# Reordering GpSimd's work in a state-space mixer's step, and moving the mean square behind the first head's scores

### What is the reference?

```python
xc = silu(causal_conv(x_ssm, conv_w_x)); Bc = silu(causal_conv(Bm, conv_w_b)); Cc = silu(causal_conv(Cm, conv_w_c))
decay = exp(dt * A); dtx = dt[..., None] * xc
def step(h, inp):
    dec_t, dtx_t, B_t, C_t = inp
    h = dec_t[..., None, None] * h + dtx_t[..., None] * B_t[:, :, None, :]
    return h, einsum('bhpn,bhn->bhp', h, C_t)
y = scan(step, h0, ...)
y = y * rsqrt(mean(y * y, axis=-1) + 1e-06) * silu(z)
out = y.reshape(B, T, H * P) @ Wout.T
```

### Which lines change?

In TensorE's program mean_square moves from ahead of both heads' scores to between them. In GpSimd's program the order of a step was newton, decay, differences, dtx2, causal, Sdl, scaled. It becomes decay, newton, dtx2, differences, Sdl, causal, scaled; in a pair's first step, which has no decay and no Sdl, it becomes newton, dtx2, differences, scaled, causal; in its last step decay, newton, differences, scaled, causal. In the first step a wait for the pair's tables stands ahead of dtx2.

```diff
@@ TensorE, step
-                if not first(it, u, c):
-                    mean_square(g, (c - 1) % CH)
                 for h in range(2):
+                    if h and not first(it, u, c):
+                        mean_square(g, (c - 1) % CH)
                     if h and c == 0 and u and todo:
                         n, i = todo.pop(0)
                         _, slot, used = order(it, n)
@@ GpSimd, step
             def step(it, p, u, c, more):
                 g = p * CH + c
                 prev = not first(it, u, c)
+                if c > 0:
+                    decay(p, u, c)
                 if prev:
                     newton(g)
-                if c > 0:
-                    decay(p, u, c)
                 if c < CH - 1:
-                    differences(p, u, c + 1)
-                    wait(pool, s.diff_sub, g + 2)
+                    if c == 0:
+                        wait(pool, s.pair_tabs, p + 1)
                     wait(pool, s.dtx_done, g + 1)
                     pool.tensor_tensor(dtx2[:, :, :, :], dtx[:, :, :, :], spread(tab_of(u, 1, c)), ALU.mult)\
                         .then_inc(s.dtx2_done, 1)
-                    causal(c + 1)
+                    differences(p, u, c + 1)
+                    wait(pool, s.diff_sub, g + 2)
                     if c > 0:
                         wait(pool, s.S_done, p * (CH - 1) + c)
                         pool.tensor_tensor(Sdl[:, :, :, :], S[:, :, :, :], spread(tab_of(u, 2, c)), ALU.mult)\
                             .then_inc(s.sdl_done, 1)
+                    elif prev:
+                        scaled(g, 1 - u, CH - 1)
+                    causal(c + 1)
+                    if c > 0:
+                        scaled(g, u, c - 1)
                 elif more:
                     differences(p + 1, 1 - u, 0)
                     wait(pool, s.diff_sub, g + 2)
-                if prev:
-                    scaled(g, u if c else 1 - u, (c - 1) % CH)
+                if c == CH - 1:
+                    scaled(g, u, c - 1)
                 if c == CH - 1 and more:
                     causal(0)
```

### What did one profiled run look like?

One profiled execution on the slowest core, in us unless ns is written; L12 is line 12 of the kernel. 1 busy time (PEld: TensorE's weight loads), 2 busy tenths in 40 slices (PEclk: granted clock), 3 DMA queues, 4 the chain that ended last, 5 costly groups with the idle time before them and its releaser, 6 DMA issues. The chain is left out here.

```text
span 2106.2 us, 32957 instructions
## 1 busy us (share of the span) xinstructions
PE 1841.4 (87%) x11624; PEld 1480.9 (70%) x11624; DVE 1370.7 (65%) x2041; ACT 1062.6 (50%) x1800; POOL 822.7 (39%) x818
## 2 busy tenths in 40 slices
PE   6888998998998998998989987478897989898997
PEld 5666777777777777777777766366675667676765
DVE  4657777877877777687777762377764555545553
ACT  2446656666656666566566562111104644545462
POOL 3015445545444545444455355110002443434341
PEclk9889999999999999999999997679997999999999
DMA  4102222233232233232222222500001000000000
GB/s 126 44 16 63 79 84 74 76 85 81 63 86 82 66 80 84 66 85 71 82 73 80 65 76 61 191 0 1 0 0 37 1 1 12 1 10 0 11 1 11
DMA packets 175482, 111.85 MB, mean 53 GB/s; under 512 B 8720, under 2 KB 172208, under 8 KB 175024
## 3 DMA queue, kind: packets, MB, share of 16 engines
q1 hardware_dynamic: 175344, 109.91, 18.8%
HBM read 107.00 MB, written 2.88 MB: 52 GB/s over the span
## 5 line engine op out<-in xcount | busy, mean ns | idle before, releaser
L828 DVE SCALAR_TENSOR_TENSOR conv<-piece,w,conv 128x1022 f32<-128x1022 f32 (+2 forms) x480 | 612.3, 1278 | 161.1 <-ACT conv L726 149.6
L77 PE MATMUL piece<-xnT_hi,w_hi 128*128 128x512 f32 x768 | 326.5, 425 | 9.8 <-DVE conv L828 8.5
L79 PE MATMUL piece<-xnT_hi,w_lo 128*128 128x512 f32 x768 | 308.1, 401 | 0.0
L78 PE MATMUL piece<-xnT_lo,w_hi 128*128 128x512 f32 x768 | 307.8, 401 | 0.0
L1899 DVE TENSOR_REDUCE at_nm<-at_S 128x1 f32<-128x128 f32 (+3 forms) x256 | 119.5, 486 | 190.5 <-PE at_S L1691 189.9
L959 POOL TENSOR_TENSOR rn<-r 128x128 f32<-128x128 f32 x64 | 25.7, 402 | 517.1 <-ACT r L746 517.1
L726 ACT ACTIVATE conv<-piece,w 128x1024 f32<-128x1024 f32 x160 | 177.6, 1110 | 93.4 <-PE piece L79 93.4
L737 ACT ACTIVATE conv<-conv 128x1024 f32<-128x1024 f32 x160 | 169.3, 1058 | 98.2 <-DVE conv L828 97.5
L1819 ACT ACTIVATE at_P<-at_S,at_nm 128x128 f32<-128x128 f32 (+3 forms) x256 | 136.1, 532 | 160.0 <-DVE at_nm L1899 159.1
L77 PEld LDWEIGHTS piece<-xnT_hi,w_hi 128*128 128x128 f32 x768 | 150.1, 195 | 44.0 <-DVE conv L828 14.2
L79 PEld LDWEIGHTS piece<-xnT_hi,w_lo 128*128 128x128 f32 x768 | 148.7, 194 | 34.3
(11 more groups left out here) (266 smaller groups left out, 4065.6 us busy)
## 6 DMA issues: line engine op xcount, KB each, us to landing
L<-cs_rows SPq DMA_DIRECT2D x64, 512.0 KB, 5.1
ecs<-ecs_rows SPq DMA_DIRECT2D x48, 512.0 KB, 5.5
rsB<-rs_rows SPq DMA_DIRECT2D x128, 128.0 KB, 3.1
w<-in_w_pack SPq DMA_DIRECT2D x16, 778.0 KB, 4.9
conv<-in_x SPq DMA_DIRECT2D x8, 512.0 KB, 5.5
conv<-in_d_w SPq DMA_DIRECT2D x2, 1024.0 KB
wo<-in_w_out SPq DMA_DIRECT2D x8, 256.0 KB, 2.8
mi_ew<-in_expert_w SPq DMA_DIRECT2D x1, 2048.0 KB
```

The costliest lines, as they stand in the source:

```text
L77: pe.matmul(out, w[0], x[0], start=first, stop=False)
L78: pe.matmul(out, w[0], x[1], start=False, stop=False)
L79: return pe.matmul(out, w[1], x[0], start=False, stop=last)
L828: dve.scalar_tensor_tensor(dst, piece[slot][:, :, 0:T - k], tap_w(u, ch, TAPS - 1 - k), dst, ALU.mult, ALU.add)\
```

### How long did it take before?

| | before |
|---|---|
| median of 3 runs | 2104.87 us (2098.14 to 2111.92) |
| profiled execution, its own time | 2107.98 us |
| its span | 2106.2 us |
| PE busy | 1841.4 us (87%) |
| DVE busy | 1370.7 us (65%) |
| ACT busy | 1062.6 us (50%) |
| POOL busy | 822.7 us (39%) |
| mean granted TensorE clock | 0.948 of full speed |

### What happened to the run time?

Slower: a run takes 0.86% more time than it did.

Over 15 runs the changed kernel takes 2117.35 us (2107.60 to 2122.06) and the kernel before 2098.42 us (2086.61 to 2111.92). The ratio is 1.0086, with a 95% interval of 1.0070 to 1.0102: 0.9% slower, 18 to 19 us. The profiled execution of the changed kernel took 2117.90 us, with a span of 2116.1 us.

What follows compares the result with a forecast made beforehand. The prediction took TensorE to bound the mixer, busy 922 of 1000 us, with VectorE limiting the gain. Of 70 us of waits over 64 steps a third was kept, 23 us, giving 2082 us, range 2056 to 2103 us.

Steps and rivals of the forecast that it cites:

- That TensorE sets the pace in the mixer, and waits for GpSimd's decay and dtx2: Mixer: TensorE busy 922 of 1000 us, waiting 34.5 us for the decay and 21.2 us for the scaled dtx.
- That most of what is won there would be lost again to waits for VectorE: Mixer scores: TensorE then waits for VectorE's S, beside the squares; only a third of 70 us is kept.
- That a moved wait costs nothing: Mixer: where TensorE waits for VectorE instead of GpSimd, the forecast counts only unkept gain out of 70 us.
- The sum, a third of 70 us: Mixer's 64 steps: 0.33 x 70 = 23 us won, giving 2082 us.
- The way to the other side that the prediction named: Mixer: mean square 1 us later delays mean, root and next tap; 38 us lost, 2143 us; slower by over 1% 0.07.

### Why was the prediction wrong?

The forecast was 2082 us, 23 us less than the 2104.87 us known then, with a range up to 2103 us. The kernel takes 2117.35 us and is 0.9% slower than the one before.

- **That TensorE sets the pace in the mixer, and waits for GpSimd's decay and dtx2:** right. Of TensorE's waits between 250 and 1250 us, 34.5 us ended with the decay and 21.2 us with dtx2, and both are all but gone after the change.
- **That most of what is won there would be lost again to waits for VectorE:** right in kind, and much too mild in size. A third of some 70 us of waits was to be kept, 23 us. The waits moved: for the slot of a projection from 7.6 to 33.9 us, for the state S from nothing to 27.4 us. TensorE's idle time per matmul fell only from 12.3 to 11.7 ns.
- **That a moved wait costs nothing:** this is the step that failed. The sum, a third of 70 us, treated idle time as the same wherever it stands, and had no term for slower matmuls behind it. Before, GpSimd's wait stood ahead of y (each chunk's output sum), and where the clock fell behind it, in five of 8 trips, y ran slowly first, while the projection's slot was not yet free, and the projection only in part (3.24 to 3.92 us; 3.01 to 3.04 us in the other three). With y early, the idle time joined into one of 2.60 to 3.25 us straight in front of the projection, whose slot opens 6.94 us after dtx (TensorE's transposed x scaled by VectorE) either way. The projection then ran at the lower clock, in part or from end to end (granted 0.50 over its first part, where y before it had 1.00), and took 4.35 to 5.49 us instead of 3.01 to 3.92 us, and the next step's dtx follows its end by 5.7 to 6.0 us, as before. That is the main cause of the measured slowdown: over the 8 trips the projection took 12.4 us more, and the interval with it, the last chunk of each trip's first pair, went from 128.4 to 140.1 us, of 13.2 us that the mixer lost in the profiled execution. With three unused matmuls in that idle time, 2.84 us of added work, the projection took 3.02 to 3.25 us and the kernel was back at 1.0005 (0.9984 to 1.0025) of the time before. With the decay late again in that step alone it came to 0.9981 (0.9968 to 0.9995).
- **The way to the other side that the prediction named, that the later mean square holds up VectorE and ScalarE, with 2143 us:** it is there and small. Alone the move gave 1.0028 (1.0014 to 1.0043), about 6 us and not 38. GpSimd's order alone gave 1.0076 (1.0048 to 1.0105).
- **Left out of the prediction, and a second cause:** the early decay falls beside VectorE's subtraction of the weights' parts, which then took up to 2.15 us instead of 0.42 us, 8.3 us more over the 8 trips. The interval ahead of the step with the projection is 18.5 us plus the length of that subtraction in every trip, and grew from 154.2 to 159.3 us. The Trainium skill's page "SBUF — State Buffer", in its section on the two separate sides, says that a GpSimd operation and a VectorE operation with two inputs in SBUF exclude each other for a whole instruction; the trace agrees, as the subtraction of 2.15 us ended 0.28 us after the decay. It is not the main cause: with it still there in seven of eight trips the kernel with the three matmuls had no loss. In sum the two take more than the 13.2 us, as the new order wins some 7 us elsewhere in the mixer.

What stays open: no run took the subtraction's part away alone; its price is read from the trips. How long it took goes with the clock over the scores ahead of it, behind a wait of 1.92 to 2.08 us for the state S: full in the three trips with a short subtraction, 0.59 to 0.68 in the five with a long one. It is not known why idle times of equal length differ in effect: with GpSimd's order alone the projections behind 3.19 and 3.25 us took 3.02 and 5.49 us. The Trainium skill's page "TensorE: Matmul & The Clock Gate", in its Part 1, says that where the clock changes depends on a phase which the kernel does not set, and varies from run to run; the two projections agree with that and do not prove it.

### What carries over to other kernels?

When a wait ahead of one group of matmuls is taken away and the next group cannot start earlier for another reason, ask which group then stands behind the longer idle time, and whether that one is on the chain. Idle time in front of work that has slack is cheaper than the same time in front of the work that everything waits for. Such a case shows as fewer matmuls in the same stretch with more busy time. It can be tested by filling the idle time with a few wide matmuls. Leaving the earlier group late in that one step did more here (0.9981 against 1.0005), as it also took the decay away from VectorE's subtraction. When an operation moves to an earlier place, look at what then runs beside it on other engines.

### What did the runs show of the hardware?

- Idle times of 2.60 to 3.25 us ahead of the projection were followed by the lower clock in all 8 trips of the changed kernel, and idle times of 1.56 us or less there, in the kernels that made the decay later, were never; with GpSimd's order alone two of 8 trips kept the full clock behind some 3.2 us. Elsewhere in the loop shorter ones were followed by the lower clock too: 2.23 to 2.39 us ahead of y in the kernel before (in five of 8 trips), and 1.92 to 2.08 us ahead of the scores in the changed kernel (in five of 8).
- With 26 more matmuls in the loop's program each of the five intervals with a jump back took 23.4 to 25.5 us instead of 18.7 to 19.1 us, with scores waiting up to 2.88 us for nothing that the profile shows, and the two without a jump took no longer; with three more matmuls none did (130.6 us for the seven).
- A VectorE subtraction of 128x256 elements in SBUF took 2.15 us instead of 0.42 us beside GpSimd's 2.41 us multiply.
